# Second attention: the value product in 32-column tiles, with each batch's tail one batch later

**Profile.** The page is one execution under the profiler, slowest core; times in us unless marked ns, Lnnn a source line. Parts: engine busy times, 40 slices in busy tenths (PEclk is TensorE's granted clock), DMA queues, the critical chain, the costliest instruction groups (busy, mean ns, idle before and its releaser), DMA issues. The chain is left out here.

```text
span 729.2 us, 8694 instructions
## 1 busy us (share of the span) xinstructions
PE 613.8 (84%) x2728; PEld 477.5 (65%) x2728; DVE 393.0 (54%) x793; ACT 210.2 (29%) x409; POOL 62.4 (9%) x70
## 2 busy tenths in 40 slices
PE   3757746989898915789999876999999999999997
PEld 2545526989888812444545354888888888888885
DVE  4557440111111128677677544776677766776775
ACT  2342221222222212444344542122222222222221
POOL 4000170000000065011111010000000000000000
PEclk9895776999999955999999968999999999999999
DMA  4078054454444011000002002334433443344331
GB/s 125 22 232 288 23 197 181 167 194 180 180 180 180 11 42 39 7 8 13 9 7 73 0 1 69 82 106 134 113 101 102 131 120 101 101 123 128 101 101 58
DMA packets 31329, 73.48 MB, mean 101 GB/s; under 512 B 5256, under 2 KB 20871, under 8 KB 30290
## 3 DMA queue, kind: packets, MB, share of 16 engines
q1 hardware_dynamic: 27986, 69.47, 29.9%
q0 software_dynamic: 1536, 2.26, 1.0%
q10 hardware_dynamic: 1792, 1.57, 0.6%
HBM read 62.12 MB, written 12.06 MB: 102 GB/s over the span
## 5 line engine op out<-in xcount | busy, mean ns | idle before, releaser
L835 PE MATMUL bank<-xts,pws 128*128 128x512 f32 x792 | 194.0, 395 | 4.9 <-DVE sg L1498 4.9
L835 PEld LDWEIGHTS bank<-xts,pws 128*128 128x128 f32 x792 | 151.3, 191 | 37.4 <-DVE sg L1498 5.7
L846 PE MATMUL bank<-its,pws 128*128 128x512 f32 x396 | 100.4, 389 | 0.6 <-DVE its L1507 0.6
L846 PEld LDWEIGHTS bank<-its,pws 128*128 128x128 f32 x396 | 74.3, 188 | 16.4 <-DVE its L1507 1.0
L755 PE MATMUL bank<-eb,vb 128*128 128x512 f32 x128 | 70.1, 633 | 10.3 <-ACT eb L1033 10.0
L663 PE MATMUL bank<-xsT,ew 128*128 128x192 f32 x352 | 73.6, 335 | 5.5 <-DVE xsT L1315 5.5
L674 PE MATMUL bank<-hh,ew 128*128 128x192 f32 x352 | 72.4, 330 | 0.6 <-ACT hh L984 0.6
L984 ACT ACTIVATE hh<-bank,ew 128x192 f32<-128x192 f32 x88 | 36.8, 420 | 114.1 <-PE bank L663 114.1
L1458 DVE TENSOR_TENSOR pws<-pw,pws 128x768 fp32r<-128x768 f32 x33 | 31.6, 959 | 64.7 <-ACT pws L1073 64.7
L1073 ACT ACTIVATE pws<-pw 128x768 fp32r<-128x768 f32 x33 | 27.9, 846 | 129.8 <-DMA pw<-in_pairs 129.8
L663 PEld LDWEIGHTS bank<-xsT,ew 128*128 128x128 f32 x352 | 60.6, 195 | 6.6 <-issue 3.5
(11 more groups left out here) (215 smaller groups left out, 576.0 us busy)
## 6 DMA issues: line engine op xcount, KB each, us to landing
ew<-in_experts SPq DMA_DIRECT2D x8, 2822.5 KB, 9.4
wb<-rwT_d SPq DMA_DIRECT2D x66, 256.0 KB, 4.3
pw<-in_pairs SPq DMA_DIRECT2D x33, 384.0 KB, 3.4
slot_x<-yg SPq DMA_DIRECT2D x1, 3456.0 KB, 13.7
slot_y<-yg SPq DMA_DIRECT2D x1, 3456.0 KB, 23.6
X<-in_x SPq DMA_DIRECT2D x1, 1024.0 KB, 6.7
ca<-in_ctx SPq DMA_DIRECT2D x8, 128.0 KB, 2.0
cx<-in_ctx SPq DMA_DIRECT2D x1, 1024.0 KB
```

What stands on the lines that cost most here:

```text
L835: mm = pe.matmul(bank[4 + 2 * n + h][:, :], pws[a][:, w, at:at + P], xts[x][:, k, h * HALF:(h + 1) * HALF], start=(k == 0 and (a, x) == PA ...
L846: mm = pe.matmul(bank[2 * n + h][:, :], pws[a][:, w, at:at + P], its[x][h][:], start=False, stop=stop and (a, x) == PASSES[-1], skip_group ...
```

**Timings so far.**

| what | value |
|---|---|
| profiled execution, its span | 729.2 us |
| time, median of 3 runs | 729.86 us |
| TensorE matmuls, busy | 613.8 us (84%) |
| VectorE, busy | 393.0 us (54%) |
| ScalarE, busy | 210.2 us (29%) |
| value product L755, 128 instructions of 128x512 | 70.1 us busy, 10.3 us idle before them |
| same stretch, 386 to 398 us | TensorE 11.16, VectorE 8.37, ScalarE 5.95 us busy of 12.00, granted clock 1.00 |

**Reference program.**

```python
def _L1_xattn_ref(q, k, v, Wq, Wk, Wv, Wfc, bfc):
    EMBED, HEADS, GROUPS = 256, 32, 8
    GROUP_HEADS, HEAD_DIM = HEADS // GROUPS, EMBED // HEADS
    N, S_, _ = q.shape
    qh = (q @ Wq.T).reshape(N, S_, HEADS, HEAD_DIM).transpose(0, 2, 1, 3)
    kh = (k @ Wk.T).reshape(N, S_, GROUPS, HEAD_DIM).transpose(0, 2, 1, 3)
    vh = (v @ Wv.T).reshape(N, S_, GROUPS, HEAD_DIM).transpose(0, 2, 1, 3)
    kh = jnp.repeat(kh, GROUP_HEADS, axis=1)
    vh = jnp.repeat(vh, GROUP_HEADS, axis=1)
    score = jnp.einsum('bhqd,bhkd->bhqk', qh, kh) / math.sqrt(HEAD_DIM)
    attn = jax.nn.softmax(score, axis=-1)
    out = jnp.einsum('bhqk,bhkd->bhqd', attn, vh)
    out = out.transpose(0, 2, 1, 3).reshape(N, S_, EMBED)
    return out @ Wfc.T + bfc

x = x + _L1_xattn_ref(_layernorm(x, axis=-1), ctx_2048, ctx_2048, ...)
```

**Patch.** The values are laid out in blocks of 32 columns, one for each group: 8 values, a column of ones, the rest zeros. Four groups are multiplied into four 32-partition strips of a bank, in two rounds that add up. ScalarE copies the undivided sums to `os`, TensorE turns them (`turn_sums`), VectorE inverts 32 denominators a row and multiplies, TensorE turns the heads back (`turn_heads`), ScalarE copies them, TensorE projects. This tail of a batch is done within the step of the next batch. All eight `eb` have buffers of their own, and the groups are taken in the order of `TURNS`. At the ends of the stage the first two steps are taken out of the loops, and two batches instead of one are left for the normalisation after the loop.

```diff
@@ -48,7 +48,10 @@
 PASSES = ((0, 0), (0, 1), (1, 0))
 PARTS = len(PASSES)
 QK = PARTS * RD
-VW = 2 * GROUPS * HD
+VT = 32
+ROUNDS = GROUPS // 4
+TURNS = tuple(2 * c + a for a in range(ROUNDS) for c in range(4))
+VR = 4 * VT
 
 E2, I2, TOP2 = 64, 64, 8
 PAIRS = E2 // 2 + 1
...
@@ -458,7 +464,8 @@
             for s in range(2):
                 pool.memset(vb[s][:], 0.0).then_inc(b_set, 1)
                 pool.wait_ge(b_set, 3 * s + 1)
-                own = vb[s][:, VW // 2:].rearrange("p (g n) -> p g n", g=GROUPS)[:, :, 0:HD]
+                own = vb[s][:].rearrange("p (a n) -> p a n", a=ROUNDS)[:, :, 0:VR]\
+                    .rearrange("p a (c n) -> p a c n", n=VT)[:, :, :, HD:HD + 1]
                 pool.memset(own, 1.0).then_inc(b_set, 1)
                 pool.wait_ge(b_set, 3 * s + 2)
                 if s == 0:
@@ -496,8 +503,9 @@
                     src = keys[0:QK, c, bass.ds(b * P, P)].bitcast(F32).unsqueeze(1).to_broadcast([QK, GPC, P])
                     pool.tensor_tensor(km[s][0:QK, c], src, by_row, ALU.mult).then_inc(b_kv[s], 1)
                     pool.wait_ge(b_kv[s], 3 * i + c + 1)
-                dst = vb[s][:, 0:GROUPS * (VW + HD)].rearrange("p (g n) -> p g n", g=GROUPS)[:, :, 0:HD]
-                src = vals[:, bass.ds(b, 1), :].rearrange("p o (g d) -> p (o g) d", d=HD)
+                dst = vb[s][:].rearrange("p (a n) -> p a n", a=ROUNDS)[:, :, 0:VR]\
+                    .rearrange("p a (c n) -> p a c n", n=VT)[:, :, :, 0:HD]
+                src = vals[:, bass.ds(b, 1), :].rearrange("p o (c a d) -> p (o a) c d", a=ROUNDS, d=HD)
                 pool.tensor_copy(dst, src).then_inc(b_kv[s], 1)
                 pool.wait_ge(b_kv[s], 3 * i + 3)
 
@@ -732,87 +740,129 @@
                 pe.matmul(bank[k][:, :], qs[s][0:QK, c, j, :], km[s][0:QK, c].rearrange("p r k -> p (r k)"),
                           start=True, stop=True).then_inc(b_s[k], 1)
 
-            def turn_maxima(i, s):
+            def turn_maxima(i, s, first=False):
                 pe.wait_ge(b_ms, 2 * (2 * i + s) + 2)
+                if not first:
+                    pe.wait_ge(b_oc[s], A_END + i + 1)
                 for c in range(GC):
                     mm = pe.transpose(bank[7][:, c * P:(c + 1) * P], mhl[:, c, :].bitcast(F32), ident)
                 mm.then_inc(b_mt, 1)
 
-            def by_key(i, s, g, first=False):
-                c, r, k = g // GPC, g % GPC, g % 2
-                if g == 0:
+            def by_key(i, s, u, first=False):
+                g, k = TURNS[u], u % 2
+                c, r = g // GPC, g % GPC
+                if u == 0:
                     pe.wait_ge(b_sm, GC * (2 * i + s) + GC)
-                if not (first and g < 2):
-                    pe.wait_ge(b_e[k], HALVES * (2 * i + s) + g // 2)
+                if not (first and u < 2):
+                    pe.wait_ge(b_e[k], HALVES * (2 * i + s) + u // 2)
                 pe.matmul(bank[2 + k][:, :], km[s][:, c, r, :], qs[s][:, c].rearrange("p j q -> p (j q)"),
                           start=True, stop=True).then_inc(b_st[k], 1)
 
-            def weigh(i, s, g):
-                k = g % 2
-                if g == 0:
+
+            def weigh(i, s, a):
+                if a == 0:
                     pe.wait_ge(b_n[s], B_N * (i + 1))
-                pe.wait_ge(b_e[k], HALVES * (2 * i + s) + g // 2 + 1)
-                pe.matmul(bank[4 + s][:, :], vb[s][:, g * VW:(g + 1) * VW], eb[k][:].rearrange("p j q -> p (j q)"),
-                          start=(g == 0), stop=(g == GROUPS - 1)).then_inc(b_pv[s] if g == GROUPS - 1 else b_w[k], 1)
-
-            def project(i, s):
+                for k in range(2):
+                    pe.wait_ge(b_e[k], HALVES * (2 * i + s) + 2 * a + 2)
+                for c in range(4):
+                    g = 4 * a + c
+                    mm = pe.matmul(bank[4 + s][c * VT:(c + 1) * VT, :], vb[s][:, g * VT:(g + 1) * VT],
+                                   eb[g][:].rearrange("p j q -> p (j q)"), start=(a == 0), stop=(a == ROUNDS - 1))
+                mm.then_inc(b_pv[s] if a == ROUNDS - 1 else b_w, 1)
+
+            def turn_sums(i, s):
+                pe.wait_ge(b_o[s], A_END + i + 2)
+                for j in range(GH):
+                    at = (2 * (j % 2) + j // 2) * P
+                    mm = pe.transpose(bank[4 + s][:, at:at + P], os_[s][:, j, :], ident)
+                mm.then_inc(b_t1[s], 1)
+
+            def turn_heads(i, s):
                 pe.wait_ge(b_n[s], B_N * (i + 2))
+                pe.wait_ge(b_oc[1 - s], A_END + i + s + 1)
+                for m in range(2):
+                    mm = pe.transpose(bank[7][:, D + m * P:D + (m + 1) * P],
+                                      onq[s][:, m * HEADS // 2:(m + 1) * HEADS // 2, :].rearrange("p h d -> p (h d)"),
+                                      ident)
+                mm.then_inc(b_t2[s], 1)
+
+            def project(i, s, rows=None):
+                pe.wait_ge(b_oc[s], A_END + i + 2)
+                if rows is not None:
+                    pe.wait_ge(b_ts[1 - s], rows + 1)
+                pe.wait_ge(b_x[1 - s], i + s + 1)
                 pe.matmul(bank[6][:, D:2 * D], cst[0:1, C_ONES:C_ONES + P], bfr[:], start=True, stop=False)
                 for m in range(2):
                     mm = pe.matmul(bank[6][:, D:2 * D], on[s][:, m, :], wfT[:, m, :], start=False, stop=(m == 1))
                 mm.then_inc(b_fc[s], 1)
 
-            def attention_step(i, s, ahead=2):
-
+            def attention_step(i, s, ahead=2, first=False):
+
+                prv = (i - 1, 1) if s == 0 else (i, 0)
                 nxt = (i, 1) if s == 0 else (i + 1, 0)
                 far = (i + 1, s)
-                for g in range(3, GROUPS):
-                    if g + 1 < GROUPS:
-                        by_key(i, s, g + 1)
-                    weigh(i, s, g)
-                    if ahead >= 1 and g < 6:
-                        score(*nxt, 2 * (g - 2))
-                        score(*nxt, 2 * (g - 2) + 1)
-                    if ahead >= 2 and g == 6:
-                        turn_rows(*far)
-                    if ahead >= 1 and g == 6:
-                        turn_maxima(*nxt)
+                by_key(i, s, 4)
+                if ahead >= 1:
+                    score(*nxt, 2)
+                by_key(i, s, 5)
+                if ahead >= 1:
+                    score(*nxt, 3)
+                weigh(i, s, 0)
+                if not first:
+                    turn_sums(*prv)
+                if ahead >= 1:
+                    score(*nxt, 4)
+                by_key(i, s, 6)
+                if ahead >= 1:
+                    score(*nxt, 5)
+                by_key(i, s, 7)
+                if ahead >= 1:
+                    score(*nxt, 6)
+                    score(*nxt, 7)
+                if not first:
+                    turn_heads(*prv)
+                if ahead >= 2:
+                    turn_rows(*far)
+                weigh(i, s, 1)
+                if ahead >= 1:
+                    turn_maxima(*nxt, first=first)
+                if not first:
+                    project(*prv, rows=far[0] if ahead >= 2 else None)
                 if ahead >= 2:
                     queries(*far)
                 if ahead >= 1:
                     by_key(*nxt, 0)
                     by_key(*nxt, 1)
-                    weigh(*nxt, 0)
                     by_key(*nxt, 2)
-                    weigh(*nxt, 1)
                     by_key(*nxt, 3)
-                    weigh(*nxt, 2)
-                project(i, s)
                 if ahead >= 2:
                     score(*far, 0)
                     score(*far, 1)
 
             turn_rows(0, 0, True)
             queries(0, 0)
-            turn_rows(0, 1)
+            pe.wait_ge(b_ts[0], 1)
+            turn_rows(0, 1, True)
             for u in range(GROUPS):
                 score(0, 0, u, True)
-            turn_maxima(0, 0)
+            turn_maxima(0, 0, True)
             by_key(0, 0, 0, True)
             by_key(0, 0, 1, True)
-            weigh(0, 0, 0)
             queries(0, 1)
             by_key(0, 0, 2)
-            weigh(0, 0, 1)
             by_key(0, 0, 3)
-            weigh(0, 0, 2)
...
@@ -1013,36 +1063,45 @@
                     act.activation(qs[s][0:RD, :, j, :], bank[0][j * RD:(j + 1) * RD, 0:D]
                                    .rearrange("p (c q) -> p c q", c=GC), ACT.Copy).then_inc(b_qh[s], 1)
 
-            def sums(i, s):
+            def copy_sums(i, s):
                 act.wait_ge(b_pv[s], i + 1)
-                act.wait_ge(b_n[s], B_N * (i + 1))
-                for h in range(2):
-                    act.activation(den[s][h * P // 2:(h + 1) * P // 2], bank[4 + s][P // 2:P, h * D:(h + 1) * D],
-                                   ACT.Copy).then_inc(b_d[s], 1)
+                act.wait_ge(b_t1[s], A_END + i + 1)
+                act.activation(os_[s][:].rearrange("p j q -> p (j q)"), bank[4 + s][:, :], ACT.Copy)\
+                    .then_inc(b_o[s], 1)
+
```

(130 more changed lines are left out.)

**Forecast.** TensorE was taken as nearly always occupied before, the waits as setting the period after: +1.2, +0.6 and -0.5 make +1.3 us a batch, about +8.5 over the loop, less about 3 at the last batch: 735.5 us, range 721 to 745.

**Outcome.** Slower: a run takes 1.2% more time than it did.

The changed kernel takes 738.36 us, the median of 4 runs (736.21 to 739.49); the kernel before took 729.05 (4 runs). The ratio is 1.0123, with a 95% interval of 1.0095 to 1.0152: slower by 1.2%. The profiled execution took 737.84 us, its span 735.9.

The account below looks back on a forecast made before the run.

Parts of the forecast that it names:

- TensorE bounds the loop: Attention loop before the change: TensorE nearly always occupied, eight value products filling 6.9 us of a 16.12 us batch.
- the halves of the float32 products queue in steps: Rounds of value products: a group's first half joins only the previous group's second; five 0.43 us steps, 2.15 us a round.
- VectorE would stop for the turned sums: Second part of a batch, scores to split maxima: VectorE waits after four maxima; 8.7 us in place of 7.5, +1.2.
- the second round would hold up the turning of the maxima: End of a batch on TensorE: round two ends about 0.6 us after the split maxima are ready, +0.6 us.
- the first part of a batch: Split maxima to next scores: projection leaves the place ahead of the scores but stands ahead of the queries, -0.5 us.
- the last batch gives back about 3 us: Last batch: fewer products and an added pair of turns give back about 3 us.
- The loop's term: Attention loop: the changes in waits together add +1.3 us a batch, about +8.5 us over the loop.
- The other side: Value rounds: pairs interleave fully, 0.9 to 1.2 us a round; each batch gains 0.4, the end 3: 724 us; faster 0.35.

**Why the slower time was forecast rightly and its mechanism was not.**

The prediction was 735.5 us (721 to 745), with slower the likeliest; 738.36 was measured. Its main mechanism was wrong, and it came within 3 us by luck: it made the rounds of products too long, which by its own sums was worth 1.7 us a batch (+1.3 where rounds of 0.9 to 1.2 us would give -0.4), and it had no term for TensorE's clock, which was worth about as much.

**The main cause of the measured loss is TensorE's clock.** The change takes so much work off TensorE that it runs dry once a batch: for 3.2 to 3.4 us, until the copied queries have landed, it has nothing to do. Behind that gap the granted clock was 0.50 for 3.5 to 7 us, and over a whole batch 0.81 to 0.90, where the kernel before had 1.00 throughout the loop. With three unneeded products in the gap alone the kernel took 728.62 us, level with the kernel before (ratio 0.9996, 0.996 to 1.0032), and the batch fell from 17.87 to 16.42 us on average, although one of the six still ran at 0.90: the clock is at least 1.45 of the 1.71 us a batch that the change lost. The Trainium skill says in "TensorE: Matmul & The Clock Gate", section "Why this matters for your kernels", that idle gaps between bursts of matmuls send the clock back to its lower level; the traces of the changed kernel agree, 1.00 ahead of the gap and 0.50 behind it.

**That TensorE bounds the loop, with the value products filling 6.9 us of each 16.12 us batch,** was right for the kernel before: TensorE was busy for 14.96 of 16.12 us. In the changed kernel it was busy for 13.2 of 17.9 us, part of that at half speed.

**That the halves of the float32 products queue in steps, so that a round of four products takes 2.15 us,** is the step that failed. Each product is two instructions, and the prediction let the first half of a group join only the second half of the group before. A round took 1.00 us at full clock. The trace of one round (counts of instructions at work in slices of 0.05 us) shows four instructions at once from the start and four more 0.45 us later. That these are the four first halves and then the four second ones is read from the counts; the trace does not name them:

```profile
374.60:374.65 0.05, 0.04 (x4) 1.00 0.00 0
...
375.00:375.05 0.05, 0.05 (x4) 1.00 0.00 0
375.05:375.10 0.05, 0.05 (x8) 1.00 0.00 0
```

(x8 is where the second four have started and the first have not ended.) The Trainium skill, in "TensorE: Matmul & The Clock Gate", Part 3, "Packing small matmuls — row/col tiling", has 3.07 times for four row tiles; here four column tiles of float32 were 3.4 times faster than four full-width products (1.00 against 3.43 us).

**That VectorE would stop for the turned sums, and make the stretch from the scores to the split of the maxima 1.2 us longer,** was right in the stop and not in its cause. The stretch became 9.28 for 7.57 us on average, 1.7 longer, but with the clock at 1.00 it took only 7.38 to 7.76 us, for 7.52 to 7.73 before. The stop is 0.89 to 0.98 us long at full clock, and 1.2 to 2.2 where the clock is halved for part or all of the round. Moving VectorE's normalisation behind two more maxima took the stop away and gained nothing (742.23 us), since the next scores stand behind the same round on TensorE.

**That the second round would hold up the turning of the maxima by 0.6 us** was wrong: the split maxima were ready at 375.71 and were turned from 375.77 on.

```profile
375.52 0.19 DVE L1442 SCALAR_TENSOR_TENSOR mhl<-mxs,mhl 128x32 fp32r<-128x32 f32 x1
...
375.77 0.44 PE L748 MATMUL bank<-cst,mhl 128*128 128x128 f32 x2
```

**That the first part of a batch, from the split of the maxima to the next scores, would get 0.5 us shorter** was wrong in sign: it took 8.74 to 8.81 us where the projection is in it, for 8.59. In the kernel before, the projection (from 394.95) ran while the transfer of the queries, issued at 393.25, was on its way. In the changed kernel it stands ahead of the queries, so the products with keys as rows (`by_key`) started 0.83 us later (3.24 after the split, 2.41 before), and the scores waited for the transfer. From the kernel before:

```profile
390.17 0.72 PE L747 MATMUL bank<-qs,km 128*128 128x512 f32 x2
...
393.25 0.51 SPq L411 DMA_DIRECT2D qs<-qs  x1
```

With the projection put behind `by_key` this part took 7.82 to 7.90 us.

**That the last batch gives back about 3 us** was right in sum only: 2.95 us came back, but 1.21 of them at the end of the stage and 1.74 at its start, which had no term. The loop's term was also added up too high: +1.3 us over the six batches is 7.8 us, not 8.5; the loop lost 10.27.

**The other side, 724 us if the halves ran together,** had its condition met and its time not: it left the clock at full speed and the longer first part unpriced. With the unneeded products and the clock at 1.00 a batch with its projection took 16.14 to 16.50 us, for 16.11 to 16.14 before. So even at full clock the loop gains nothing from the tiles in this order: the chain of waits had taken TensorE's place as the bound. With the projection moved behind `by_key` as well, and two unneeded products instead of three, a batch with the clock at 1.00 took 15.25 to 15.66 us, but the end of the stage got 3.06 us longer (29.93 for 26.87), and the kernel took 729.99 us.

What makes the clock fall stays open in part. With a gap of 3.2 to 3.4 us or of 1.7 us it fell in every batch, and with the gap filled it still fell in one of six batches (three unneeded products) and in two of six (two of them, with the projection moved), without such a gap ahead of it.

**What to carry to other kernels.**

Before taking work off the busiest engine, ask what its work hides: on TensorE, count the idle time that will be left, and price the stretch behind it at half clock too. Price a tail that moves one step later by what it pushes back in the new place, in each engine's own order, not by its length. Here the tiles saved 4.6 us a batch against full-width products in the same new order (17.9 for 22.5), but that order with full-width products was 6.3 us longer than the old one (22.5 for 16.2), fallen clock included.

**What the runs showed of the hardware.**

- Four float32 products in 32-column tiles ran side by side although each is two instructions: four instructions together, four more about 0.45 us later; 1.00 us for the round at full clock, 1.87 at half.
- Unneeded products in an idle gap made the kernel faster by 1.3% (ratio to before 0.9996 for 1.0123): the clock was 1.00 in five of six batches where it had been 0.81 to 0.90 in all six, and the stretch ahead of the gap's end stayed as long as it was (8.7 to 8.8 us).
- A gap of 1.7 us (the projection moved) still left the clock at 0.81 to 0.90 over the batches, and with that gap filled it fell in two of six batches too, though each batch has the same work: 17.0 us where it fell, 15.5 where it held.
